# Cross-attention block with a mixture of experts: the last three experts as three products of rounded parts

### What does this kernel compute?

```python
x = x + tanh(g_xattn) * xattn(ctx_1024, layernorm(x))      # 16 heads of 64, 375 + 112 keys
xf = layernorm(x)                                          # 224 tokens a core
scores = softmax(xf @ gate_w.T)                            # 4 routed experts, top 2
comb = normalised top-2 weights, zero elsewhere
g = silu(einsum('nh,eih->eni', xf, eg)); u = einsum('nh,eih->eni', xf, eu)   # I = 688
y = einsum('enh,ne->nh', einsum('eni,ehi->enh', g * u, ed), comb)
y = y + silu(xf @ sg.T) * (xf @ su.T) @ sd.T               # one shared expert
x = x + tanh(g_ffn) * y
```

### What was edited?

Experts 2, 3 and 4 are computed from rounded parts. ScalarE copies each expert's weights to F32R (`w_h`, six pieces of 720 columns); VectorE subtracts that from the weights and writes the rest (`w_l`, over the raw tile). `xnT` and every unit of `h` are split in the same way. All subtractions are VectorE's; GpSimd gets no new work. The twelve routing steps stand in one stretch after the last unit of expert 0.

```diff
+    FIRST_SPLIT = 2
+    PIECES = 6
+    PW = FW // PIECES                 # 4320 // 6 = 720
...
+        w_l = {e: sb(two, f"w_l{e}", [P, FW], F32R) for e in range(FIRST_SPLIT, E1)}
+        w_h = {e: sb(two, f"w_h{e}", [P, FW], F32R) for e in range(FIRST_SPLIT, E1)}
...
 TensorE, hidden(n):
-                if m == 0:
+                if m == 0 and split(n):
+                    pe.wait_ge(ew_lo, pieces_done(e, PIECES - 1))
...
-                        mm = pe.matmul(to[n % 2][0:width, 0:N],
-                                       w[:, c * GU + at:c * GU + at + width], xnT[:, c, :],
-                                       start=(c == 0), stop=(c == C - 1))
+                        if split(n):
+                            mm = three(to[n % 2][0:width, 0:N], w_h[e][:, cols], w_l[e][:, cols],
+                                       xnT_h[:, c, :], xnT_l[:, c, :], c == 0, c == C - 1)
...
 TensorE, down(n):
+                elif split(n):
+                    pe.wait_ge(h_lo_done, split_count(n))
...
+                    if split(n):
+                        mm = three(yb[e % 2][b][0:L, 0:D], h_h[:, m, ls], h_l[:, m, ls],
+                                   w_h[e][:, cols], w_l[e][:, cols], m == 0, m == MT)
...
 ScalarE:
+            def expert_hi(e, i):
+                if i == 0:
+                    act.wait_ge(expert_in[e], 64)
+                cols = slice(i * PW, (i + 1) * PW)
+                act.activation(w_h[e][:, cols], raws[e][:, cols], ACT.Copy).then_inc(ew_hi, 1)
+            def units_hi(n):
+                act.wait_ge(h_mul, done(n))
...
+                act.activation(h_h[:, n % M6, :], h[:, n % M6, :], ACT.Copy
+                               ).then_inc(h_hi_done, 1)
...
+                if split(n - 1):
+                    units_hi(n - 1)
+                if n == TOKENS + 1:
+                    for i in range(3):
+                        expert_hi(FIRST_SPLIT, i)
+                for to, i in pieces_at(n, TOKENS - 1):
+                    if to > FIRST_SPLIT or i >= 3:
+                        expert_hi(to, i)
...
 VectorE:
+            def weights_lo(e, i):
+                dve.wait_ge(ew_hi, pieces_done(e, i))
+                cols = slice(i * PW, (i + 1) * PW)
+                dve.tensor_tensor(w_l[e][:, cols], raws[e][:, cols], plain(w_h[e][:, cols]),
+                                  ALU.subtract).then_inc(ew_lo, 1)
+            def units_lo(n):
+                dve.wait_ge(h_hi_done, split_count(n))
...
+                dve.tensor_tensor(h_l[:, m, :], h[:, m, :], plain(h_h[:, m, :]), ALU.subtract
+                                  ).then_inc(h_lo_done, 1)
...
                 hidden_units(n)
-                if M6 - 1 <= n < M6 + ROUTED // 2 - 1:
-                    i = n - M6 + 1
-                    route_step(2 * i)
-                    route_step(2 * i + 1)
+                if n == MT:
+                    for i in range(ROUTED):
+                        route_step(i)
+                    dve.wait_ge(xn_hi, 1)
+                    dve.tensor_tensor(xnT_l[:, :, :], xnT[:, :, :], plain(xnT_h[:, :, :]),
+                                      ALU.subtract).then_inc(xn_lo, 1)
+                if split(n - 1):
+                    units_lo(n - 1)
+                if n == M6:
+                    weights_lo(FIRST_SPLIT, 0)
+                for to, i in pieces_at(n, M6 - 1):
+                    if to > FIRST_SPLIT or i > 0:
+                        weights_lo(to, i)
```

More of the change, by code:

```diff
@@ L66, in flamingo_block @@
     FULL = GUW + MT * D
+    FIRST_SPLIT = 2
+    PIECES = 6
+    PW = FW // PIECES
+    assert FW % PIECES == 0
     def plain(part):
@@ L142, in flamingo_block @@
         assert FW <= B * (2 * CT + 1) * D + C * INNER
-        raw2 = sb(two, "raw2", [P, FW])
-        raw3 = sb(two, "raw3", [P, FW])
-        raw4 = sb(two, "raw4", [P, FW])
+        loaded = ExitStack()
+        raw2 = sb(loaded, "raw2", [P, FW])
+        raw3 = sb(loaded, "raw3", [P, FW])
+        raw4 = sb(loaded, "raw4", [P, FW])
+        loaded.close()
+        w_l = {e: sb(two, f"w_l{e}", [P, FW], F32R) for e in range(FIRST_SPLIT, E1)}
+        w_h = {e: sb(two, f"w_h{e}", [P, FW], F32R) for e in range(FIRST_SPLIT, E1)}
+        xnT_h = sb(two, "xnT_h", [P, C, N], F32R)
+        xnT_l = sb(two, "xnT_l", [P, C, N], F32R)
+        h_h = sb(two, "h_h", [P, M6, N], F32R)
+        h_l = sb(two, "h_l", [P, M6, N], F32R)
         sl = sb(two, "sl", [P, 2, N])
@@ L210, in flamingo_block @@
             sem, ("gate_mm", "up_mm", "silu_done", "h_mul", "down_mm", "y_out"))
+        ew_hi, ew_lo, xn_hi, xn_lo, h_hi_done, h_lo_done = map(
+            sem, ("ew_hi", "ew_lo", "xn_hi", "xn_lo", "h_hi_done", "h_lo_done"))
         t_gate, t_up, t_silu, t_mul, t_turned, t_units = map(sem, (
@@ L223, in done, with split, pieces_at, split_count @@
             return n - TOKENS + 1
+        def split(n):
+            return n // M6 >= FIRST_SPLIT
+        def pieces_at(n, first):
+            e, m = divmod(n - first, M6)
+            return [(FIRST_SPLIT + e, m)] if 0 <= e < E1 - FIRST_SPLIT else []
+        def split_count(n):
+            return n - FIRST_SPLIT * M6 + 1
+        def pieces_done(e, i):
+            return PIECES * (e - FIRST_SPLIT) + i + 1
         def score_banks(b, j):
@@ L633, in hidden @@
                 w = raws[e]
-                if m == 0:
+                if m == 0 and split(n):
+                    pe.wait_ge(ew_lo, pieces_done(e, PIECES - 1))
+                    if e == FIRST_SPLIT:
+                        pe.wait_ge(xn_lo, 1)
+                elif m == 0:
                     pe.wait_ge(expert_in[e], 64)
@@ L649, in hidden @@
                     for c in range(C):
-                        mm = pe.matmul(to[n % 2][0:width, 0:N],
-                                       w[:, c * GU + at:c * GU + at + width], xnT[:, c, :],
-                                       start=(c == 0), stop=(c == C - 1))
+                        cols = slice(c * GU + at, c * GU + at + width)
+                        if split(n):
+                            mm = three(to[n % 2][0:width, 0:N], w_h[e][:, cols], w_l[e][:, cols],
+                                       xnT_h[:, c, :], xnT_l[:, c, :], c == 0, c == C - 1)
+                        else:
+                            mm = pe.matmul(to[n % 2][0:width, 0:N], w[:, cols], xnT[:, c, :],
+                                           start=(c == 0), stop=(c == C - 1))
                     mm.then_inc(signal, 1)
@@ L666, in down @@
                         pe.wait_ge(y_out, B * (e - 1))
+                cols = slice(GUW + m * D, GUW + (m + 1) * D)
                 for b in batches:
-                    pe.matmul(yb[e % 2][b][0:L, 0:D], h[:, m, b * L:(b + 1) * L],
-                              raws[e][:, GUW + m * D:GUW + (m + 1) * D],
-                              start=(m == 0), stop=(m == MT)).then_inc(down_mm, 1)
+                    ls = slice(b * L, (b + 1) * L)
+                    if split(n):
+                        mm = three(yb[e % 2][b][0:L, 0:D], h_h[:, m, ls], h_l[:, m, ls],
+                                   w_h[e][:, cols], w_l[e][:, cols], m == 0, m == MT)
+                    else:
+                        mm = pe.matmul(yb[e % 2][b][0:L, 0:D], h[:, m, ls], raws[e][:, cols],
+                                       start=(m == 0), stop=(m == MT))
+                    mm.then_inc(down_mm, 1)
             routing(0)
@@ L845, in units @@
                                ).then_inc(t_units, 1)
+            def expert_hi(e, i):
[5 more added lines that the diff above has]
+                act.wait_ge(h_mul, done(n))
+                if n // M6 > FIRST_SPLIT:
+                    act.wait_ge(down_mm, B * (n - M6 + 1))
+                    act.wait_ge(h_lo_done, split_count(n - M6))
+                act.activation(h_h[:, n % M6, :], h[:, n % M6, :], ACT.Copy
+                               ).then_inc(h_hi_done, 1)
             silu_rows(0)
@@ L859, in _ @@
                     units(1)
+                if n == TOKENS + 1:
+                    act.wait_ge(xnT_done, B)
+                    act.activation(xnT_h[:, :, :], xnT[:, :, :], ACT.Copy).then_inc(xn_hi, 1)
+                if split(n - 1):
+                    units_hi(n - 1)
+                if n == TOKENS + 1:
+                    for i in range(3):
[3 more added lines that the diff above has]
+                        expert_hi(to, i)
+            units_hi(E1 * M6 - 1)
         @block.vector
@@ L1164, in hidden_units @@
                     dve.wait_ge(rest_zeroed, 1)
-                if e > 0:
+                if 0 < e <= FIRST_SPLIT:
                     dve.wait_ge(down_mm, B * (n - M6 + 1))
+                elif e > FIRST_SPLIT:
+                    dve.wait_ge(h_lo_done, split_count(n - M6))
                 up = (ub if m < MT else gb)[n % 2]
@@ L1170, in hidden_units @@
                                   ).then_inc(h_mul, 1)
+            def weights_lo(e, i):
[5 more added lines that the diff above has]
```

(13 more changed lines are left out.)

### What does the profiler show before the change?

How to read it: one execution, slowest core, us unless ns; L and a number is a source line. 1 busy time by engine, 2 the same in 40 slices (tenths; PEclk the granted TensorE clock), 3 DMA queues, 4 the chain that set the end, 5 groups by cost and what they waited for, 6 DMA issues and landing times.

```text
span 190.8 us, 3086 instructions; the slowest of 8 cores (189.0 to 190.8 us)
## 1 busy us (share of the span) xinstructions
PE 182.6 (96%) x1152; PEld 153.2 (80%) x1152; DVE 104.9 (55%) x241; ACT 89.5 (47%) x195; POOL 52.1 (27%) x65
## 2 busy tenths in 40 slices
PE   6999996999999999999999999899999999999993
PEld 6967674987788888879778797388998999999982
DVE  6494999699889767656844844221523311311321
ACT  3056999764899568663855644231111111112110
POOL 1187644922497313112442221003000000000000
PEclk9999999999999999999999999999999999999999
DMA  2898440029202920000000000999950000000001
GB/s 44 243 252 302 115 140 0 2 65 317 85 0 61 332 77 3 0 0 0 3 0 2 5 0 5 292 275 306 315 202 3 0 0 0 0 3 0 0 0 48
DMA packets 10090, 16.68 MB, mean 87 GB/s; under 512 B 942, under 2 KB 8028, under 8 KB 10076
## 3 DMA queue, kind: packets, MB, share of 16 engines
q1 hardware_dynamic: 9932, 16.49, 28.0%
q10 hardware_dynamic: 144, 0.01, 0.0%
HBM read 16.26 MB, written 0.23 MB: 86 GB/s over the span
## 4 chain that ended last, share of the span: by engine, by line
PE 80%; DVE 8%; DMA 5%; SPq 3%; POOL 1%; issue 1%; ACT 0%
PE bank L650 19%; PE bank L668 13%; PE bank L516 8%; PE bank L490 7%; PE bank L345 6%; DMA raw<-in_wkv 5%; DVE keys L940 5%; PE bank L347 5%; PE bank L346 5%; PE bank L474 4%; PE bank L614 4%; PE bank L475 4%; PE bank L391 4%; SPq L283 2%; PE bank L400 2%; DVE rows L904 1%
## 5 line engine op out<-in xcount | busy, mean ns | idle before, releaser
L650 PE MATMUL bank<-xnT,raw 128*128 128x224 f32 (+1 forms) x188 | 39.7, 353 | 0.0
L650 PEld LDWEIGHTS bank<-xnT,raw 128*128 128x128 f32 (+1 forms) x188 | 35.2, 189 | 1.7
L1169 DVE TENSOR_TENSOR h<-bank,sl 128x224 f32<-128x224 f32 (+1 forms) x26 | 10.2, 392 | 43.2 <-PE bank L650 35.6
L1240 POOL TENSOR_SCALAR prob<-prob,rinv 112x487 f32<-112x487 f32 x32 | 22.0, 699 | 43.3 <-DVE rinv L977 43.3
L856 ACT ACTIVATE sl<-bank 128x224 f32<-128x224 f32 (+1 forms) x26 | 9.3, 356 | 48.0 <-PE bank L650 48.0
L668 PE MATMUL bank<-raw,h 128*112 128x256 f32 x120 | 29.8, 379 | 0.0
L758 ACT ACTIVATE prob<-bank,nmax 112x487 f32<-112x487 f32 x32 | 21.0, 663 | 15.2 <-DVE nmax L970 15.2
L668 PEld LDWEIGHTS bank<-raw,h 128*112 128x112 f32 x120 | 21.2, 177 | 3.2
L940 DVE TENSOR_TENSOR keys<-bank,keys 64x488 fp32r<-64x488 f32 x32 | 21.2, 664 | 1.8 <-ACT keys L729 1.2
L970 DVE TENSOR_REDUCE nmax<-bank 112x1 f32<-112x487 f32 x32 | 19.6, 655 | 1.9 <-PE bank L475 1.8
L729 ACT ACTIVATE keys<-bank 64x488 fp32r<-64x488 f32 x32 | 18.2, 570 | 0.6
(11 more groups left out here) (115 smaller groups left out, 279.3 us busy)
## 6 DMA issues: line engine op xcount, KB each, us to landing
raw<-in_gate_upT SPq DMA_DIRECT2D x5, 1392.0 KB, 8.5
raw<-in_downT SPq DMA_DIRECT2D x5, 640.0 KB, 9.8
raw<-in_wkv SPq DMA_DIRECT2D x4, 256.0 KB, 8.0
wq<-in_wq SPq DMA_DIRECT2D x1, 1024.0 KB, 10.9
raw<-in_wkv SPq DMA_DIRECT2D x2, 512.0 KB, 11.9
raw<-in_wo SPq DMA_DIRECT2D x1, 1024.0 KB, 6.9
ctx_raw<-in_ctx SPq DMA_DIRECT2D x6, 125.0 KB
raw<-in_downT SPq DMA_DIRECT2D x10, 64.0 KB, 10.4
```

Source lines behind the costliest of these rows:

```text
L650: mm = pe.matmul(to[n % 2][0:width, 0:N], w[:, c * GU + at:c * GU + at + width], xnT[:, c, :], start=(c == 0), stop=(c == C - 1))
L1240: pool.tensor_scalar(prob[:, n % 4, 0:SK], prob[:, n % 4, 0:SK], rinv[:, n:n + 1], 1.0, ALU.mult, ALU.mult).then_inc(normed, 1)
```

### How long did it take before?

| | before |
|---|---|
| time, median of 3 | 192.39 us |
| profiled execution, its time / its span | 192.59 / 190.8 us |
| TensorE busy (share of span) | 182.6 us (96%) |
| VectorE / ScalarE / GpSimd busy | 104.9 / 89.5 / 52.1 us |
| chain that ended last, TensorE's share | 80% |
| gate and up products (L650) on TensorE | 39.7 us |
| down products (L668) on TensorE | 29.8 us |
| granted TensorE clock | 1.00 in each stretch from 100 us to the end |

### Faster or slower?

New time over old: 0.9657, so faster.

| | before | after |
|---|---|---|
| time, median of 4 runs each, taken together | 192.10 us (191.07 to 193.1) | 185.48 us (185.43 to 185.67) |
| ratio, 95% interval | | 0.9657 (0.9604 to 0.9711): faster |
| profiled execution, its time / its span | 192.59 / 190.8 us | 185.45 / 183.6 us |
| TensorE busy | 182.6 us (96%) | 175.5 us (96%) |
| VectorE / ScalarE / GpSimd busy | 104.9 / 89.5 / 52.1 us | 125.6 / 107.9 / 52.3 us |

The account below looks back on a forecast made before the run. The prediction took TensorE to bound the kernel from about 146 us on. Its sum was 192.4 - 5.7 (products) + 0.6 (waits) = 187.3 us, range 185.9 to 189.8 us.

Parts of the forecast that it names:

- The price of the products: Gate, up and down products of three experts: three rounded products replace each F32 one, 1.9 us less an expert, 5.7 us saved.
- VectorE keeps up: In a unit of the expert stage VectorE has 1.75 us of work against TensorE's 2.05 us, so it mostly keeps up.
- The rival: While preparing experts 3 and 4, a subtraction piece takes 1.75 us, TensorE waits, the time is 193 us; held for unlikely.
- The routing in one stretch costs nothing: It delays VectorE while TensorE has the shared expert's down products in hand, so it should cost nothing.
- The allowance for waits: 0.6 us for waits around an expert's addition and the short sixth unit, and the longer chain at the very end.
- The slowest core's start: Before the expert stage: no term given; the sum simply starts from 192.4 us.

### Why the mechanism was right and the time forecast too high

**The main cause.** The kernel became faster because TensorE, which bounds the stage of the experts without a gap, takes less time for three rounded products than for one F32 product: 0.33 against 0.38 us for a gate or up product, 0.35 against 0.43 us for a down product. An expert has 22 of the first and 12 of the second. The stage fell from 70.28 to 64.56 us on every core, by 5.7 us. With all of the new work kept but a single F32 product in place of each three it took 70.29 us, and the time was that of the kernel before (ratio 1.0016, 0.9978 to 1.0055). With three products in the down part alone it took 67.69 us, so 2.6 us are the down part's and 3.1 us that of gate and up.

**The price of the products: right to 0.3 us.** The prediction took the spacing of the rounded products of the attention part, for three 0.34 us with 224 moving columns and 0.35 us with 256, and came to 11.6 us an expert and 5.7 us saved before waits; unrounded, its own numbers give 3 x 1.86 = 5.6 us. Measured: an expert went from 13.50 to 11.53 us, so 3 x 1.97 = 5.9 us before waits, and the stage kept 5.7 us of them. A gate or up part took 0.33 us and not 0.34 us, and the sixth unit of an expert, whose products are narrower, 0.31 us. Rows of the same shapes elsewhere in the kernel gave the pace here.

**VectorE keeps up: right.** The prediction forecast 0.95 us for a subtraction of 720 columns (its rate of 0.66 us for 488 gives 0.98 us), measured 0.90 us, and 0.39 us for the rest of `h`, measured 0.38 us. In the stretch of expert 3 VectorE was busy for 9.81 of 11.50 us and TensorE for all of it. The rival, that a subtraction with both operands in SBUF goes at the rate of the one that had taken 1.18 us for 488 columns, did not come true. The prediction held it for unlikely because GpSimd was at work beside that one, and the traces bear this out: on other cores and in other executions the same subtraction took from 0.67 to 1.73 us, longer by just as much as an earlier subtraction on GpSimd overlapped it (rows in the last section), and GpSimd was idle in the stage of the experts. Had the rival come true, its forecast of 193 us would have been near: with each subtraction made twice, 1.8 us a piece, the kernel took 193.34 us and the stage 71.5 us. The Trainium skill, VectorE: DVE Perf Modes, "The perf-mode tier table (the rule you actually need)", has an F32 operation on two tensors in SBUF at its slowest rate, 1×, with 2293 ns for 2048 elements. The trace agrees: 720 columns took 0.900 us and 224 took 0.384 us, so 1.04 ns a column and 0.15 us beside, and an estimate from these gives 2.28 us for 2048.

**The routing in one stretch costs nothing: right.** The kernel with all the new work but single F32 products has it too, and its stage is as long as before to 0.01 us.

**The allowance for waits: a term that was too large.** The prediction gave 0.6 us for waits around the addition of an expert and the short sixth unit, and for the longer chain of silu, product, rounding and rest at the very end. In experts 2 and 3 none of it came: VectorE had 1.7 us to spare in an expert, TensorE's down product of a unit comes about a unit after the rest that it reads, and TensorE was busy for all of the 11.50 us looked at. What remains is the end. Three products in the last expert alone won 1.8 us, while each of the two others is worth 1.97 us, so the end costs about 0.2 us. There TensorE is held up: the rest of the fifth unit of expert 4 is done at about 178.87 us, the down products that read it begin at 178.91 us, and three starts there take 0.48 us instead of 0.35 us. The term should have been 0.2 us, and the gain of the stage 5.7 us where the prediction had 5.1 us.

**The slowest core's start: the step that failed most, a term put at nothing.** The time is that of the slowest of eight cores, and the sum started from the 192.4 us of three runs as if they were a property of the program. In the profiled execution before, the slowest core began the stage of the experts at 117.16 us, the one after at 115.70 us; the code ahead of it is the same. The repeats show that this is chance: the kernel before, run again, took 192.02 us (190.69 to 193.54) with the slowest core 0.3 to 2.2 us over the median core, and the changed kernel, run again, 186.84 us (ratio 0.9718, 0.9683 to 0.9754) with 0.85 to 2.05 us. The four runs of the result had 0.35 to 0.5 us. A large part of it is a core whose TensorE was granted a lower clock for a short time: in one execution 0.58 of it from 28 to 32 us, which cost 1.5 us. In 57 runs of the kernel before the slowest core lay 1.6 us over the median core where its mean clock was 0.989 to 0.991 (32 runs) and 0.7 us where it was 0.998 or more. In the four runs of the result of the changed kernel no core had a mean clock under 0.997; in five of its six later runs the slowest core had one of 0.988 to 0.991. How a core comes by it is not shown. So of the 6.6 us between the medians of the result 5.7 us are the change's and about 0.9 us the draw's. The 0.6 us of the stage, these 0.9 us, and 0.3 us from a start of 192.4 rather than 192.1 us make the 1.8 us by which the time lies under the 187.3 us forecast, and it came 0.4 us under the range. Without the draw it would have been 186.4 us, inside the range; so are the 186.84 us of the repeated runs.

### What carries over to other kernels?

Price a change of number format by how far apart the starts of the same shapes lie elsewhere in the same trace, for the stationary and the moving width both, and multiply; single durations of matmuls overlap and mislead. Where a helper engine has spare time in each unit and the consumer runs a unit later, give nothing for waits except at the end of the kernel. And with several cores, take the change from the length of its stage on every core, and widen the range of the time by what the slowest core's lead-in wanders: here 0.3 to 2.6 us over the median core in 57 runs of the kernel before, against a gain of 5.7 us. Where the granted clocks of the cores are on record, look in each run for one that is below the others.

### What did the runs show of the hardware?

- The pace of rounded products went with the width of the stationary tile (the operand that is loaded first; the other one moves through): with 224 moving columns they start 0.111 us apart with 128 columns stationary and 0.103 us with 112, as the sixth unit of expert 3 shows (after the change):

```profile
166.02 0.26 PE L376 MATMUL bank<-xnT_h,w_h 128*112 128x224 f32 x1
...
166.33 0.27 PE L376 MATMUL bank<-xnT_h,w_h 128*112 128x224 f32 x1
```

  Three take 0.31 us there against 0.33 us. The Trainium skill, TensorE: Matmul & The Clock Gate, "LDWEIGHTS (loading the stationary operand)", gives the load as the columns over 1.2, that is 107 ns for 128 and 93 ns for 112. An estimate from that page, that the load paces these products, comes 4 ns under the 0.111 us and 10 ns under the 0.103 us. No run here tells it apart from other causes.
- A subtraction on VectorE took longer by the time for which an earlier one on GpSimd still ran. The subtraction of 488 columns with both operands in SBUF that took 1.18 us on core 7 of the kernel before, the same one on core 7 of the repeated changed kernel, and on core 2 in the first profile of the changed kernel, each below the GpSimd row that overlaps it:

```profile
11.41 2.52 POOL L1228 TENSOR_TENSOR wkv_lo<-raw,wkv_hi 128x512 fp32r<-128x512 f32 x2 [0.58 <-DVE rows L904]
...
13.27 1.18 DVE L927 TENSOR_TENSOR kv_l<-val,kv_h 128x488 fp32r<-128x488 f32 x1
```

```profile
10.07 2.52 POOL L1330 TENSOR_TENSOR wkv_lo<-raw,wkv_hi 128x512 fp32r<-128x512 f32 x2 [0.85 <-ACT wkv_hi L746]
...
12.47 0.67 DVE L1001 TENSOR_TENSOR kv_l<-val,kv_h 128x488 fp32r<-128x488 f32 x1
```

```profile
12.47 1.23 POOL L1330 TENSOR_TENSOR kv_l<-val,kv_h 128x488 fp32r<-128x488 f32 x1
12.50 1.73 DVE L1001 TENSOR_TENSOR kv_l<-val,kv_h 128x488 fp32r<-128x488 f32 x1
```

  GpSimd's earlier subtraction ended at 13.93, 12.59 and 13.70 us, so it overlapped VectorE's for 0.66, 0.12 and 1.20 us. What is left of the three times is 0.52, 0.55 and 0.53 us, and on all 32 cores of the four profiled executions of the two kernels it is 0.51 to 0.55 us, while the subtraction took 0.67 to 1.73 us.
- An F32 product of 224 columns costs 0.378 us, 3.4 times one rounded product of 0.111 us. The Trainium skill, FP8 and Floating Point Precision, "TensorE Precision Notes", speaks of four passes for full F32; the trace shows two records for each such product.
- Two cores of one execution treated alike by the program were granted different clocks. Between 24 and 28 us TensorE of both was idle for 1.8 and 1.7 us; from 28 to 32 us one was granted 0.58 of its clock, so most of that time the lower of its two levels, 1.2 GHz, and the other 1.00, which is 2.4 GHz. Their spans were 184.3 and 182.6 us. The Trainium skill, TensorE: Matmul & The Clock Gate, "What's actually happening", has the clock follow recent activity; the first core agrees, and why the second kept its clock is left open.
